# Graph block on one core: rows taken seven gathers behind GpSimd, one-hots with two steps innermost

**Profile.** How to read it: one execution, slowest core, us unless ns; L and a number is a source line. 1 busy time by engine, 2 the same in 40 slices (tenths; PEclk the granted TensorE clock), 3 DMA queues, 4 the chain that set the end, 5 groups by cost and what they waited for, 6 DMA issues and landing times.

```text
span 1131.5 us, 20720 instructions
## 1 busy us (share of the span) xinstructions
PE 853.0 (75%) x4990; PEld 509.3 (45%) x4990; DVE 832.7 (74%) x2874; ACT 719.0 (64%) x1082; POOL 833.3 (74%) x835
## 2 busy tenths in 40 slices
PE   6237778878887887878878788788778887861588
PEld 6234445444454444545544444354444454431355
DVE  7796677777776877787767777777687677776675
ACT  4258567666775775777766757767676577610375
POOL 5577777777777777777777777777777777775772
PEclk9669999998998998999889989999899899975699
DMA  8865777787778778877877778778777787774353
GB/s 214 217 178 182 208 227 221 226 229 228 219 222 232 222 217 228 236 227 219 232 230 226 213 218 232 214 215 231 228 230 206 211 246 224 213 234 154 96 149 101
DMA packets 87037, 239.09 MB, mean 211 GB/s; under 512 B 20084, under 2 KB 46172, under 8 KB 73757
## 3 DMA queue, kind: packets, MB, share of 16 engines
q1 hardware_dynamic: 60028, 181.51, 51.6%
q0 software_dynamic: 26768, 56.54, 21.1%
q10 hardware_dynamic: 144, 0.13, 0.0%
HBM read 122.44 MB, written 115.68 MB: 210 GB/s over the span
## 4 chain that ended last, share of the span: by engine, by line
POOL 71%; issue 22%; PE 4%; DMA 2%; DVE 1%; ACT 0%; POOLq 0%; DVEq 0%; ACTq 0%
POOL ring L536 68%; POOL ring L566 3%; PE pM L757 1%; PE pT L748 1%; PE pO L899 0%; DMA ring<-run_rows,end_i 0%; PE pM L877 0%; PE pH L887 0%; PE pM L878 0%; DMA X<-x_dram 0%; DMA B_rows<-AB 0%; DVE stats L947 0%; DMA ring<-B_rows,src_t 0%; DMA run_rows<-fix,fix_i 0%; PE pM L859 0%
## 5 line engine op out<-in xcount | busy, mean ns | idle before, releaser
L536 POOL DMA_INDIRECT ring<-B_rows,src_t x760 | 768.6, 1011 | 240.8 <-issue 231.3
L817 PE MATMUL pM<-edges,AB 128*128 128x384 bf16 x2352 | 616.0, 346 | 0.0
L817 PE MATMUL pM<-edges,tiles 128*128 128x384 bf16 x1176 | 410.9, 349 | 176.3 <-DVE edges L1059 169.9
L1059 DVE TENSOR_SCALAR edges<-pT,tiles 128x384 bf16<-128x384 bf16 x504 | 206.3, 409 | 164.9 <-DMA ring<-B_rows,src_t 158.0
L817 PEld LDWEIGHTS pM<-edges,AB 128*128 128x128 bf16 x2352 | 243.9, 104 | 154.4 <-issue 37.9
L1141 DVE SCALAR_TENSOR_TENSOR ring<-ring,keep 128x128 f32<-128x128 f32 x832 | 285.2, 343 | 0.0
L647 ACT ACTIVATE edges<-edges,ones 128x1536 bf16<-128x1536 bf16 x168 | 264.7, 1576 | 5.5
L817 PEld LDWEIGHTS pM<-edges,tiles 128*128 128x128 bf16 x1176 | 122.1, 104 | 322.0 <-DVE edges L1059 246.5
L1129 DVE SCALAR_TENSOR_TENSOR ring<-ring,drop 128x128 f32<-128x128 f32 x760 | 259.2, 341 | 9.8 <-DMA ring<-B_rows,src_t 5.7
L644 ACT ACTIVATE edges<-names_more,tiles 128x384 bf16<-128x384 f32 x336 | 178.9, 604 | 91.4 <-PE pM L817 84.4
L644 ACT ACTIVATE edges<-w_both,tiles 128x384 bf16<-128x384 f32 x336 | 178.7, 603 | 73.6 <-PE pM L817 69.4
(11 more groups left out here) (148 smaller groups left out, 377.3 us busy)
## 6 DMA issues: line engine op xcount, KB each, us to landing
run_rows<-ring SPq DMA_DIRECT2D x103, 1024.0 KB, 5.1
ring<-edge_attr_dram SPq DMA_DIRECT2D x104, 448.0 KB
ring<-B_rows,src_t POOLq DMA_INDIRECT x760, 3.0
ring<-edge_attr_dram SPq DMA_DIRECT2D x104, 60.0 KB
X<-x_dram SPq DMA_DIRECT2D x6, 448.0 KB, 6.6
B_rows<-AB SPq DMA_DIRECT2D x6, 448.0 KB, 3.1
names_more<-pe_names SPq DMA_DIRECT2D x12, 192.0 KB
fix<-pe_keys SPq DMA_DIRECT2D x24, 96.0 KB
```

The lines of the kernel that those rows point to most:

```text
L536: pool.indirect_dma_start(gat[:, s, j, :], None, B_rows, bass.IndirectOffsetOnAxis(ap=src_t[:, k0 + j:k0 + j + 1], axis=0), engine_sem=gat ...
L817: mm = pe.matmul(pGT[q], B_parts[part][:, t, :], hot, start=(t == 0 and part == 0), stop=(t == NT - 1 and part == 2))
L1059: dve.tensor_scalar(oh_dve_at(q * (used + 1) + m), keys[q], node_key[:, t:t + 1], None, ALU.is_equal).then_inc(oh_dve_ready, 1)
```

**Starting point.**

| what | value |
|---|---|
| time, median of 3 runs | 1131.96 us (1131.52 to 1132.83) |
| the profiled execution, time / span | 1133.19 us / 1131.5 us |
| busy PE / DVE / ACT / POOL | 75% / 74% / 64% / 74% of the span |
| gathers of the main stage (line 536) | first starts at 35.4 us, last at 1034.2 us |
| gathers of line 536, min / median / max | 940 / 945 / 2809 ns |
| idle time ahead of them | 231.3 us in 759 gaps, put down to issue |
| time from a gather's issue to landing, min / median / max | 2.4 / 3.0 / 7.8 us |

**Computes.**

```python
h = maximum(layernorm(x), 0)
msg = concat([h[dst], h[src] - h[dst]]) @ W.T + b
x = x + relu(segment_max(msg, dst))               # layer 1
h = maximum(layernorm(x), 0)
agg = segment_sum(edge_attr, dst)                 # layer 2
x = x + mlp(concat([h, agg, u]))                  # 384 -> 128 -> 128 -> 128
```

**Modification.** VectorE's wait on `gather_issued` asks for five gathers more: for step j it had to reach the slot's first gather + j + 3, now + j + 8. The one-hots of the histogram are laid out with two steps innermost (`oh_lo` had four, `oh_hi` eight), and TensorE reads them with the strides that follow.

```diff
+BEHIND = 7
-        QUAD = CHUNK // 2
-        oh_lo = sb("oh_lo", [P, SLOTS, 2, P, QUAD], BF16)
-        oh_hi = sb("oh_hi", [P, SLOTS, NT, CHUNK], BF16)
+        TWOS = CHUNK // 2
+        oh_lo = sb("oh_lo", [P, SLOTS, TWOS, P, 2], BF16)
+        oh_hi = sb("oh_hi", [P, SLOTS, TWOS, NT, 2], BF16)
...
-        low_words = pT[:, 0, KEYS:KEYS + P * QUAD // 2]
-        high_words = pT[:, 1, KEYS:KEYS + NT * CHUNK // 2]
+        low_words = pT[:, 0, KEYS:KEYS + P]
+        high_words = pT[:, 1, KEYS:KEYS + NT]
...
-                    mm = pe.matmul(pH[:, 0:NT], oh_lo[:, s, j // QUAD, :, j % QUAD], oh_hi[:, s, :, j], ...
+                    mm = pe.matmul(pH[:, 0:NT], oh_lo[:, s, j // 2, :, j % 2], oh_hi[:, s, j // 2, :, j % 2], ...
...
             def low_bits(i, s, h):
-                k0 = i * (SLOTS * CHUNK) + s * CHUNK + h * QUAD
+                n = CHUNK // 2
+                k0 = i * (SLOTS * CHUNK) + s * CHUNK + h * n
                 dve.tensor_tensor(
-                    oh_lo[:, s, h], low_of,
-                    lo_b[:, bass.ds(k0, QUAD)].rearrange("p (a k) -> p a k", a=1).to_broadcast([P, P, QUAD]),
+                    oh_lo[:, s, h * (n // 2):(h + 1) * (n // 2)], low_of.to_broadcast([P, n // 2, P, 2]),
+                    lo_b[:, bass.ds(k0, n)].rearrange("p (a c k) -> p a c k", c=1, k=2).to_broadcast([P, n // 2, P, 2]),
                     ALU.is_equal).then_inc(onehots, 1)
             def high_bits(i, s):
-                    oh_hi[:, s], high_of,
-                    hi_b[...].rearrange("p (a k) -> p a k", a=1).to_broadcast([P, NT, CHUNK]),
+                    oh_hi[:, s], high_of.to_broadcast([P, TWOS, NT, 2]),
+                    hi_b[...].rearrange("p (a c k) -> p a c k", c=1, k=2).to_broadcast([P, TWOS, NT, 2]),
...
                         dve.wait_ge(gathered[s][j], i * 16 + 16)
                         if picks(i):
-                            dve.wait_ge(gather_issued, gathers_before(i, s) + j + 3)
+                            dve.wait_ge(gather_issued, gathers_before(i, s) + j + 1 + BEHIND)
```

More of the change, by code:

```diff
@@ L215, in gnn_block @@
         keys = [w.bitcast(BF16) for w in key_words]
-        low_words = pT[:, 0, KEYS:KEYS + P * QUAD // 2]
-        high_words = pT[:, 1, KEYS:KEYS + NT * CHUNK // 2]
-        low_of = low_words.bitcast(BF16).rearrange("p (n k) -> p n k", k=QUAD)
-        high_of = high_words.bitcast(BF16).rearrange("p (n k) -> p n k", k=CHUNK)
+        low_words = pT[:, 0, KEYS:KEYS + P]
+        high_words = pT[:, 1, KEYS:KEYS + NT]
+        low_of = low_words.bitcast(BF16).rearrange("p (a n k) -> p a n k", a=1, k=2)
+        high_of = high_words.bitcast(BF16).rearrange("p (a n k) -> p a n k", a=1, k=2)
         pGT = [pM[:, q, 0:EPICK] for q in range(2)]
@@ L784, in histogram @@
                 for j in range(CHUNK):
-                    mm = pe.matmul(pH[:, 0:NT], oh_lo[:, s, j // QUAD, :, j % QUAD], oh_hi[:, s, :, j], start=False, stop=False,
+                    mm = pe.matmul(pH[:, 0:NT], oh_lo[:, s, j // 2, :, j % 2], oh_hi[:, s, j // 2, :, j % 2], start=False, stop=False,
                                    skip_group_check=True)
@@ L929, in _ @@
             dve.tensor_copy(oh_lo[:, SLOTS - 1, 0], iota_i[:].rearrange("p (n a) -> p n a", a=1).to_broadcast(
-                [P, P, QUAD])).then_inc(dve_own, 1)
-            dve.tensor_copy(oh_hi[:, SLOTS - 1], iota_i[:, 0:NT].rearrange("p (n a) -> p n a", a=1).to_broadcast(
-                [P, NT, CHUNK])).then_inc(dve_own, 1)
+                [P, P, 2])).then_inc(dve_own, 1)
+            dve.tensor_copy(oh_hi[:, SLOTS - 1, 0], iota_i[:, 0:NT].rearrange("p (n a) -> p n a", a=1).to_broadcast(
+                [P, NT, 2])).then_inc(dve_own, 1)
             dve.tensor_copy(part_f[:], part_i[:]).then_inc(dve_own, 1)
@@ L1075, in high_bits @@
                 dve.tensor_tensor(
-                    oh_hi[:, s], high_of,
-                    hi_b[:, bass.ds(k0, CHUNK)].rearrange("p (a k) -> p a k", a=1).to_broadcast([P, NT, CHUNK]),
+                    oh_hi[:, s], high_of.to_broadcast([P, TWOS, NT, 2]),
+                    hi_b[:, bass.ds(k0, CHUNK)].rearrange("p (a c k) -> p a c k", c=1, k=2).to_broadcast(
+                        [P, TWOS, NT, 2]),
                     ALU.is_equal).then_inc(onehots, 1)
@@ L1153, in _ @@
                             ).then_inc(dve_own, 1)
-            dve.tensor_copy(high_words, oh_hi[:, SLOTS - 1].rearrange("p n k -> p (n k)").bitcast(F32)
+            dve.tensor_copy(high_words, oh_hi[:, SLOTS - 1, 0].rearrange("p n k -> p (n k)").bitcast(F32)
                             ).then_inc(dve_own, 1)
```

**Forecast.** GpSimd's chain of 760 gathers was taken to bound the main stage; three quarters of the 15 us put down to VectorE, about 11 us, would go, giving 1120 us, 8 times in 10 between 1107 and 1134 us.

**Effect.** The kernel now needs 2.8% less time.

The changed kernel takes 1101.96 us (1100.14 to 1103.08, 4 runs) against 1132.39 us of before measured beside it: the ratio is 0.972, with a 95% interval of 0.970 to 0.975, so about 30 us less. The profiled execution spans 1100.2 us.

What follows compares the result with a forecast made beforehand.

Steps and rivals of the forecast that it cites:

- the term of 15 us: Main stage's 760 gathers: VectorE lengthens each by about 20 ns against line 566's 991 ns; three quarters of 15 us saved.
- gathers 0.3 us and more longer than the others would stay: Main stage: the longer stretches of 0.3 us and more stay, since line 566 has them too.
- which operation holds a gather up: Main stage: a bf16 VectorE operation running over a gather's middle holds it up by 0.06 to 0.13 us.
- that the count would decide: VectorE's steps: five gathers later nearly every landing is in, so each step starts just as a gather ends.
- the layout and the end: New layout costs or saves nothing on the path; the later VectorE catches up in the last loop.
- The way to slower: Bad fixed phase: half the main stage's gathers get 0.1 us more, ending at about 1153 us; slower had chance 0.12.

**Why the prediction had the side right and the size wrong.**

The measured time lies below the range given (1107 to 1134 us): 30 us were gained where 11 us were forecast.

**The main cause, shown.** GpSimd issues 760 gathers one after the other, 0.30 us apart, and a gather is held up if VectorE, at the gather's start, is in the middle of a running maximum or sum, which read two tensors from SBUF: of those that began 0.1 to 0.2 us before a gather, 116 of 118 went with a gather over 0.96 us in the kernel before. Before, steps fell at any phase, and 208 of the 699 gathers after 120 us took over 0.96 us; after the change 75 did. The later count starts many steps just after the end of a gather, so that a one-hot, and neither of those two operations, is under way when the next gather starts. The gathers' total fell from 768.6 to 737.5 us, the span from 1131.5 to 1100.2 us. The later count alone gave 1099.0 us, the new layout alone 1132.8 us. With the second tensor of those operations taken from PSUM (a constant there, the gathered rows loaded and not used), and the old count, the kernel took 1087.5 us and none of the 696 gathers after 120 us took over 0.96 us. With the new count, but the running maximum ahead of the one-hot and begun 0.16 us before a gather's start, it took 1129.1 us; with that same order and the running maximum begun 0.07 us before, 1099.5 us.

What the Trainium skill says bears on this: "SBUF — State Buffer", section "Who interferes with whom", has VectorE instructions with two SBUF inputs contend with GpSimd instructions that read SBUF, and has the order of issue decide which of them waits. The run with the second input in PSUM (1087.5 us against 1132.4 us) agrees, and so does a wait in either direction: in the kernel at 1099.5 us the running maximum takes 0.40 us instead of 0.34 us and the gather keeps its 0.94 us. VectorE's wait is a short one, though: a running maximum that begins 0.15 to 0.18 us into a gather takes its usual 0.34 us and does not wait for the gather's end.

**The step that failed: the term of 15 us.** I took the gathers of the last stage (line 566), 991 ns on average, for ones that VectorE all but leaves alone, and so put only 20 ns of the main stage's 1011 ns a gather down to VectorE, 15 us in all, of which I counted on three quarters. They were not left alone. In the trace of before, a last-stage gather:

```profile
1064.97 1.27 POOL L566 DMA_INDIRECT ring<-run_rows,end_i  x1 [0.30 <-issue]
```

and VectorE at that time:

```profile
1064.72 0.69 DVE L1266 SCALAR_TENSOR_TENSOR X<-tiles,X 128x512 f32<-128x512 f32 x1
1065.55 0.87 DVE L1278 BATCH_NORM_STATS2 stats<-X 128x6 f32<-128x128 f32 x4
```

Again an operation with two SBUF tensors (line 1266) is under way at the gather's start. The level without this hold-up is the main stage's 950 ns of the kernel with a second input in PSUM, so 61 ns a gather, 46 us, was to be had (1011 less 950, times 760), and the change took 31 us of it, two thirds. I had also said that gathers 0.3 us and more longer than the others would stay, as the last stage has them too. For the same reason that was wrong: after 120 us, gathers over 1.2 us went from 67 to 10, and what they took beyond 0.944 us each from 26.6 to 4.3 us.

**Wrong: which operation holds a gather up.** I blamed bf16 one-hots over the gather's middle, from one pair of gathers, one of 1.00 us that started at 412.14 and one of 0.94 us. The gather of 1.00 us also had a running sum under way at its start:

```profile
411.99 0.34 DVE L1141 SCALAR_TENSOR_TENSOR ring<-ring,keep 128x128 f32<-128x128 f32 x1
```

It began 0.15 us before the gather, and that alone makes 1.00 us: the 10 gathers of both traces with a running sum 0.16 us before them took 1.00 to 1.01 us. The one-hot was a bystander. I had taken the f32 operations, the running maximum and sum, to be harmless over the gather's middle; they are, but not over its start. That the forecast had the side right was in part luck: the fixed place in time that I thought good because the one-hot is over early is good because it keeps the running maximum and sum away from the gather's start.

**Right, for about half of the steps: that the count would decide.** Between 200 and 950 us, 338 of 652 steps begin after idle time of VectorE 0.12 to 0.14 us after a gather's end; before, most steps (524 of 632) followed the step before without a gap. The waits for gathers ahead of one-hots fell from 158.0 to 28.4 us.

**Right: the layout and the end.** The layout is worth nothing here (ratio 1.000, 0.997 to 1.002) though it shortens the histogram's matmuls from 269 to 189 ns. The later VectorE costs nothing at the end: from the last gather's start to the end of the span it was 97.3 us before (1131.5 less 1034.2) and is 96.9 us after (1100.2 less 1003.3).

**The way to slower**, a bad fixed place of the steps against the gathers, was real in kind: the kernel at 1129.1 us, with the running maximum begun 0.16 us before a gather, loses 27 of the 30 us (1129.1 less 1102.0). It is still no slower than the kernel before (ratio 0.998, 0.995 to 1.001), and the change did not land on it.

**What to carry to other kernels.**

Where GpSimd issues indirect gathers end to end, look at the spread of one gather's length, and sort the gathers by which VectorE operation is under way at their start: here operations that read two tensors from SBUF were the ones to move, by waiting for the end of GpSimd's own instruction so that another operation fills that moment. Giving one input a place in PSUM took the hold-up away altogether, but with a constant there; what it costs to bring the real data to PSUM, no run here shows. A stage is a baseline without contention only if its timeline shows none, and where the steps fall against the gathers is read from the trace of the kernel at hand: with the running maximum ahead of the one-hot, moving one wait by one place cost 30 us (1099.5 to 1129.1 us).

**What the runs showed of the hardware that was not expected.**

- The moment that matters is narrow: a running sum that began 0.03 us before the gather made 12 of 15 gathers take 1.13 or 1.14 us, one that began with it left all 5 at 0.94 us.
- The wait goes both ways. Over the six traces with both tensors in SBUF, 489 running maxima and sums that began in the last 0.1 us before a gather took 0.36 us or more; all ended 0.32 or 0.33 us after the gather's start, and none of those gathers took over 0.96 us. What decides who waits is open.
- The hold-up can run through two operations in a row: 0.46 us (1.40 against 0.94 us) where maximum and sum followed each other. At the same place some gathers wait for one of them only (1.00 beside 1.26 us); why is open.
- The order of two waits ahead of one instruction moved the running maximum's recorded start from 0.07 to 0.16 us before the next gather.
- A one-hot with one input in PSUM was under way, with over 0.12 us still to run, at the start of 512 of the 699 gathers after the change, and none of these took over 0.96 us.
